# Convolution row combinations moved to VectorE, one row phase used uncombined with even and odd rows apart

**Profiler page.** The page is one execution under the profiler, slowest core; times in us unless marked ns, Lnnn a source line. Parts: engine busy times, 40 slices in busy tenths (PEclk is TensorE's granted clock), DMA queues, the critical chain, the costliest instruction groups (busy, mean ns, idle before and its releaser), DMA issues.

```text
span 525.7 us, 9521 instructions; the slowest of 8 cores (520.1 to 525.7 us)
## 1 busy us (share of the span) xinstructions
PE 443.1 (84%) x2854; PEld 290.4 (55%) x2854; DVE 337.5 (64%) x704; ACT 295.5 (56%) x702; POOL 179.0 (34%) x270
## 2 busy tenths in 40 slices
PE   6778689467987899989999999999999883578993
PEld 3678678456833444545545445444455431478993
DVE  3999379256586778867777677687796241234552
ACT  3515223111264776686887768876777881325662
POOL 4584734611242421123411224221222124034543
PEclk9998999788999999999999999999999996588998
DMA  8752320232020033400134200239600003415110
GB/s 209 220 179 89 130 89 1 47 74 50 4 53 0 15 72 68 139 1 1 36 73 98 88 1 16 59 71 236 119 3 1 0 20 99 120 39 120 35 33 26
DMA packets 22275, 35.92 MB, mean 68 GB/s; under 512 B 6027, under 2 KB 17196, under 8 KB 21522
## 3 DMA queue, kind: packets, MB, share of 16 engines
q1 hardware_dynamic: 20818, 32.23, 24.3%
q0 software_dynamic: 1408, 3.09, 2.1%
HBM read 23.36 MB, written 6.30 MB: 56 GB/s over the span
## 4 chain that ended last, share of the span: by engine, by line
PE 28%; issue 6%; ACT 5%; SPq 5%; DVE 5%; POOL 3%; another core or an unknown queue 1%; DMA 1%; ACTq 0%; DVEq 0%; POOLq 0%
PE ring L675 15%; PE CV L675 6%; PE O L675 6%; SPq L609 5%; ACT P L1078 3%; DVE rm L1311 2%; POOL out L1745 1%; DMA stack_second<-parts 1%; DVE tok_rows L1353 1%; DVE sums L1325 1%; PE CV L868 1%; ACT P L1110 0%; POOL rmp L1595 0%; ACT qk L1047 0%
## 5 line engine op out<-in xcount | busy, mean ns | idle before, releaser
L1311 DVE TENSOR_REDUCE rm<-ring 120x1 f32<-120x360 f32 x384 | 182.7, 526 | 45.6 <-PE ring L675 42.2
L1078 ACT ACTIVATE P<-ring 120x360 f32<-120x360 f32 x384 | 152.7, 476 | 46.6 <-PE ring L675 45.8
L675 PE MATMUL ring<-big 128*120 128x360 bf16 (+1 forms) x384 | 101.1, 333 | 19.6 <-DVE rm L1311 8.7
L675 PE MATMUL ring<-stack_second 96*120 96x360 bf16 (+1 forms) x384 | 97.9, 329 | 4.4 <-ACT P L1078 1.9
L675 PEld LDWEIGHTS ring<-big 128*120 128x120 bf16 (+1 forms) x384 | 49.2, 134 | 60.9 <-issue 28.1
L675 PEld LDWEIGHTS ring<-stack_second 96*120 96x120 bf16 (+1 forms) x384 | 47.7, 132 | 51.0 <-issue 31.7
L675 PE MATMUL ring<-x_parts,wch 128*128 128x360 f32 x196 | 60.3, 380 | 8.3 <-DVE x_parts L1227 8.2
L1595 POOL CAST rmp<-rm 120x6 bf16<-120x6 f32 x96 | 20.3, 212 | 130.7 <-DVE rm L1320 100.2
L516 POOL TENSOR_TENSOR turned<-raw 128x1140 f32<-128x1140 f32 x15 | 37.9, 2524 | 42.4 <-DVE x_parts L1227 29.2
L1227 DVE TENSOR_TENSOR x_parts<-turned,x_parts 128x1140 fp32r<-128x1140 f32 x16 | 34.4, 2148 | 27.2 <-ACT x_parts L1015 26.4
L675 PEld LDWEIGHTS ring<-x_parts,wch 128*128 128x128 f32 x196 | 39.6, 209 | 11.4 <-DVE x_parts L1227 9.5
(11 more groups left out here) (160 smaller groups left out, 589.7 us busy)
## 6 DMA issues: line engine op xcount, KB each, us to landing
raw<-x SPq DMA_DIRECT2D x5, 1140.0 KB, 7.1
big<-parts SPq DMA_DIRECT2D x96, 45.0 KB, 2.1
stack_second<-parts SPq DMA_DIRECT2D x96, 45.0 KB, 2.1
w<-c_w SPq DMA_DIRECT2D x16, 256.0 KB, 3.9
big<-w_conv SPq DMA_DIRECT2D x6, 448.0 KB, 9.3
tile_rows<-sorted_rows SPq DMA_DIRECT2D x5, 483.8 KB, 6.6
sorted_rows<-c_empty SPq DMA_DIRECT2D x1, 1935.0 KB, 16.6
sorted_rows<-c_empty SPq DMA_DIRECT2D x1, 1209.4 KB, 20.6
```

What stands on the lines that cost most here:

```text
L675: return nc.tensor.matmul(out_ap, lhsT, rhs, start=start, stop=stop, skip_group_check=True, **kw)
L1078: nc.scalar.activation(P[n % NP][:, j % 2, :], half(use)[0:KB, :], ACT.Exp, scale=SCALE).then_inc(read[slot(use)], 1)
L1311: nc.vector.tensor_reduce(rm[u % 2][:, n // 2, n % 2:n % 2 + 1], half(use)[0:KB, :], AX.X, ALU.max).then_inc(read[slot(use)], 1)
```

**Timings so far.**

| | us |
|---|---|
| median of 3 runs (lowest, highest) | 527.94 (527.42, 533.47) |
| the profiled execution | 527.59 |
| its span, slowest core (all cores) | 525.7 (520.1 to 525.7) |
| busy: PE, weight load, DVE, ACT, POOL | 443.1, 290.4, 337.5, 295.5, 179.0 |
| mean granted TensorE clock, die 0, die 1 | 0.934, 0.939 |

**Reference program.**

```python
# x (16, 128, 60, 108); the layer tables are cut
feat = unfold(x, 7, 7, stride 3, 3, pad 3, 3)          # (16, 20 * 36, 128 * 49)
h = einsum('blc,hc->blh', feat, L0_tok_W) + L0_tok_b   # a 7x7 convolution, stride 3: 720 tokens of 128
h = h + attn0(layernorm(h))      # 8 heads of 16, position factors on q and k, softmax, out projection
# the last layer: attention, then one expert of 8 for each token
q, k, v = (layernorm(h) @ Wq + bq, ... @ Wk + bk, ... @ Wv + bv)
o = softmax(q k^T / 4) v @ Wo + bo
t = layernorm(x + o)
probs = softmax(t @ gate_W + gate_b)
out = (gelu(t @ W1[idx] + b1[idx]) @ W2[idx] + b2[idx]) * max(probs)      # idx = argmax(probs)
h = h + out
```

**Patch.** The even and the odd rows of each row phase are laid out apart, loaded by a transfer of their own and kept in separate blocks of `raw`. Phase 2 is not combined any more: its even rows (11 with the zero row above) and its odd rows are used as they are, each for two groups of weights and two sums. Phase 1 and phase 0 keep 3 and 4 kinds. So an image has 9 kinds, and two of them have 14 taps: 77 taps instead of 70, and 2 x 77 x 3 = 462 products. The row combinations and the weight sums that GpSimd made are now made by VectorE (`combine`, `sum_weights`), and GpSimd has none left. Each kind runs through its taps pass by pass (high x high, low weights, low rows), and waits for the low rows only ahead of the third pass. The places of the first chain and of the first maxima, the order of the loads and the first kinds' warm-up are set anew. In the diff, a removed function that stands above is cut to its first line.

```diff
 HROWS = HO // 2
 XCOLS = (WI + 2 * PAD) // STRIDE
 XROW = STRIDE * XCOLS
 ROWS_IN = HI // STRIDE
+PROWS = HROWS + 1
+ODD, EVEN = 0, 1
 KINDS = (
-    (1, 0, (1, -1), 0, 0), (1, 2, (1, -1), 1, 3), (1, 1, None, 2, 1),
-    (2, 0, (1, -1), 3, 0), (2, 2, (1, -1), 4, 3), (2, 1, None, 5, 1),
-    (0, 1, (2, 1), 6, 1), (0, 2, (1, -1), 7, 2), (0, 0, (2, -1), 8, 0), (0, 3, (1, -1), 9, 3),
+    (2, (EVEN, 0), None, PROWS, ((0, 0, 0), (1, 3, 1))), (2, (ODD, 0), None, HROWS, ((1, 0, 0), (0, 3, 0))),
+    (1, (EVEN, 0), (ODD, 0, -1), HROWS, ((2, 0, 0),)), (1, (EVEN, 1), (ODD, 0, -1), HROWS, ((3, 3, 0),)),
+    (1, (ODD, 0), None, HROWS, ((4, 1, 0),)),
+    (0, (ODD, 0), (EVEN, 1, 1), HROWS, ((5, 1, 0),)), (0, (EVEN, 1), (ODD, 0, -1), HROWS, ((6, 2, 0),)),
+    (0, (EVEN, 0), (EVEN, 1, -1), HROWS, ((7, 0, 0),)), (0, (ODD, 1), (ODD, 0, -1), HROWS, ((8, 3, 0),)),
 )
+LOAD_KINDS = ((0, 2), (2, 5), (5, 9))
 NK = len(KINDS)
-LOAD_KINDS = ((0, 3), (3, 6), (6, NK))
-RAW_PHASES = (1, 2, 0)
+RAW_PHASES = (2, 1, 0)
 SUMS = 4
 X_BUFFERS, T_BUFFERS = 3, 2
-KH_ORDER = (1, 4, 2, 5, 0, 3, 6)
-WARM = (2, 3, 3)
-IMAGE_TAPS = NK * KH
+KH_ORDER = (2, 5, 1, 4, 0, 3, 6)
+WGROUPS = 1 + max(w for _, _, _, _, feeds in KINDS for w, _, _ in feeds)
+PHASE0_W = WGROUPS - 4
+WARM = (5, 4)
+TAPS_OF = tuple(KH * len(feeds) for _, _, _, _, feeds in KINDS)
+IMAGE_TAPS = sum(TAPS_OF)
 CONV_TAPS = B * IMAGE_TAPS
 LAST_KIND = B * NK - 1
...
-def first_of_sum(k):
-    return not any(KINDS[n][4] == KINDS[k % NK][4] for n in range(k % NK))
+def sums_of_kind(k):
+    return [acc for _, acc, _ in KINDS[k % NK][4]]
+def first_of_sum(k, acc):
+    return not any(acc in sums_of_kind(n) for n in range(k % NK))
 def last_of_sum(k):
-    return not any(KINDS[n][4] == KINDS[k % NK][4] for n in range(k % NK + 1, NK))
+    return k % NK >= NK - SUMS
+def new_weights(k):
+    used = {w for n in range(k) for w, _, _ in KINDS[n][4]}
+    return [w for w, _, _ in KINDS[k][4] if w not in used]
...
+FIRST_AT = {"mean.0": 3, "mean.1": 3, "var.0": 7, "var.1": 9, "q.0": 12, "qp.0": 12, "k.0": 13, "kp.0": 14,
+            "q.1": 16, "qp.1": 17, "k.1": 18, "kp.1": 19, "v.0": 21, "v.1": 23}
+CONSTS_AT = IMAGE_TAPS + 2
+MAX0_AT, MAX0_TAPS, MAX0_FIRST = IMAGE_TAPS + 28, 44, 36
 ROWS_AFTER = 12
...
-        def rows_from(n, k, first, half=None):
...
+        def rows_from(n, parity, first, rows):
+            return raw[:, n % 2, parity, first:first + rows, :]
+        def turned_of(k):
+            return turned[:, turned_no(k) % T_BUFFERS, :, :]
+        def source(k):
+            _, _, (parity, first), other, rows, _ = kind_of(k)
+            return rows_from(load_no(k), parity, first, rows) if other is None else turned_of(k)
+        def x_part(k, part):
+            return x_parts[:, k % X_BUFFERS, part, 0:kind_of(k)[4], :]
         def wait_rows(eng, k):
-            n = load_no(k)
...
+            n, (_, _, (parity, _), other, _, _) = load_no(k), kind_of(k)
+            for p in sorted({parity, *(other or (parity,))[0:1]}):
+                eng.wait_ge(raw_in[n % 2][p], 16 * (n // 2 + 1))
         def wait_kind(eng, k):
-            m, _, _, _, _, acc = kind_of(k)
-            use = f"conv{m}.{acc}"
             if last_of_sum(k):
+                use = f"conv{k // NK}.{sums_of_kind(k)[0]}"
                 eng.wait_ge(full[slot(use)], filled(use))
             else:
                 eng.wait_ge(kind_done, sum(not last_of_sum(n) for n in range(k + 1)))
...
-            def load_rows(n, half=None):
+            def load_rows(n, parity):
                 m, p = divmod(n, len(RAW_PHASES))
-                if n >= 2:
+                if n >= 2 and parity == EVEN:
                     last = (n - 2) // len(RAW_PHASES) * NK + LOAD_KINDS[(n - 2) % len(RAW_PHASES)][1] - 1
                     if KINDS[last % NK][2] is None:
                         sp.wait_ge(x_split, last + 1)
                     else:
-                        sp.wait_ge(x_turned, turned_no(last))
-                r0, r1 = (0, ROWS_IN) if half is None else (half * (ROWS_IN // 2), (half + 1) * (ROWS_IN // 2))
-                sp.dma_start(raw[:, n % 2, 1 + r0:1 + r1, :], x[m, :, RAW_PHASES[p], r0:r1, :]).then_inc(
-                    first_in[half] if n == 0 else raw_in[n % 2], 16)
+                        sp.wait_ge(x_turned, turned_no(last + 1))
+                first = 1 if parity == EVEN else 0
+                sp.dma_start(raw[:, n % 2, parity, first:first + HROWS, :], x[m, :, RAW_PHASES[p], parity, :, :]).then_inc(
+                    raw_in[n % 2][parity], 16)
             def load_weights(g):
                 sp.dma_start(raw_group(g), w_conv[:, KH * g:KH * (g + 1), :]).then_inc(w_in[g], 16)
...
-            load_rows(0, 0)
-            load_rows(0, 1)
+            load_rows(0, EVEN)
             load_weights(0)
             load_weights(1)
-            sp.wait_ge(first_in[1], 16)
-            load_rows(1)
+            load_rows(0, ODD)
+            sp.wait_ge(raw_in[0][EVEN], 16)
+            load_rows(1, EVEN)
+            load_rows(1, ODD)
             sp.wait_ge(w_in[0], 16)
-            for g in range(2, KH):
-                load_weights(g)
-            load_rows(2)
+            load_weights(2)
+            load_weights(3)
+            sp.wait_ge(w_in[1], 16)
+            load_weights(4)
+            load_weights(6)
+            load_weights(5)
+            load_rows(2, EVEN)
+            load_rows(2, ODD)
             for name in FIRST_LOADS:
                 sp.dma_start(K[name][:], consts[name]).then_inc(first_loaded, 16)
             for n in range(3, B * len(RAW_PHASES) - 1):
-                load_rows(n)
+                load_rows(n, EVEN)
+                load_rows(n, ODD)
             for name in LOADS:
                 if name not in FIRST_LOADS:
                     sp.dma_start(K[name][:], consts[name]).then_inc(rest_loaded, 16)
-            load_rows(B * len(RAW_PHASES) - 1)
+            load_rows(B * len(RAW_PHASES) - 1, EVEN)
+            load_rows(B * len(RAW_PHASES) - 1, ODD)
...
-            def conv_tap(k, kw):
...
+            def conv_tap(k, tap):
+                m, _, _, _, _, feeds = kind_of(k)
+                def product(weights, part, n, first=False, last=False):
+                    feed, at = divmod(n, KH)
+                    w, acc, row = feeds[feed]
+                    col = at % STRIDE * XCOLS + at // STRIDE
+                    return mm(half(f"conv{m}.{acc}").rearrange("p (r w) -> p r w", w=WO), weights[:, KH * w + at, :],
+                              x_part(k, part)[:, row:row + HROWS, col:col + WO], start=first, stop=last)
+                passes, each = ((wch, 0), (wcl, 0), (wch, 1)), KH * len(feeds)
+                for n in range(len(passes) * tap, len(passes) * (tap + 1)):
+                    p, n = divmod(n, each)
+                    w, acc, _ = feeds[n // KH]
+                    starts = p == 0 and n % KH == 0 and first_of_sum(k, acc)
+                    if p == 0 and n == 0:
+                        pe.wait_ge(x_high, k + 1)
+                    if p == 2 and n == 0:
+                        pe.wait_ge(x_split, k + 1)
+                    if m == 0 and p < 2 and n % KH == 0 and w in new_weights(k):
+                        pe.wait_ge((w_high, w_split)[p], w + 1)
+                    if starts:
+                        free(f"conv{m}.{acc}")
+                    weights, part = passes[p]
+                    ends = p == 2 and n == each - 1
+                    last = product(weights, part, n, first=starts, last=(ends and last_of_sum(k)))
+                    if ends:
+                        last.then_inc(full[slot(f"conv{m}.{acc}")] if last_of_sum(k) else kind_done, 1)
...
+                        pe.wait_ge(w_in[0], 16)
                     for _ in range(count):
                         mm(BANKS["O"][:, 0, 0:HL], sq[:, 0:C], sq[:, 0:HL])
             warm_up()
             pe.wait_ge(cleared, CLEARED)
             for t in range(CONV_TAPS):
-                conv_tap(*divmod(t, KH))
+                conv_tap(*tap_of(t))
...
                     wait_kind(act, k - X_BUFFERS)
                 if kind_of(k)[3] is None:
                     wait_rows(act, k)
-                elif k:
...
                 else:
-                    last = nc.scalar.activation(x_part(k, 0), source(k), ACT.Copy)
-                last.then_inc(x_high, 1)
+                    act.wait_ge(x_turned, turned_no(k + 1))
+                nc.scalar.activation(x_part(k, 0), source(k), ACT.Copy).then_inc(x_high, 1)
             def high_weights(w):
                 g, scale = W_SOURCE[w]
-                if w in (2, 5):
-                    act.wait_ge(w_added, w // 3 + 1)
-                elif w in (6, 7):
-                    act.wait_ge(w_summed, w - 4)
+                if scale != 1.0:
+                    act.wait_ge(w_summed, w - PHASE0_W + 2)
+                elif w == 4:
+                    act.wait_ge(w_added, 1)
                 else:
                     act.wait_ge(w_in[g], 16)
```

(180 more changed lines are left out.)

78 lines of the change are left out of this document (5 added, 73 removed).

**Forecast.** The prediction took TensorE in the convolution to wait on VectorE's low rows, slowed by GpSimd. Convolution 8 us earlier (-13 us to the maxima, +5.1 us behind), perhaps 10: 527.9 - 9 = 519 us; stated 518.7 us, range 512 to 526.

**After the run.** The edit saved 5.0% of the run time.

| | before | after |
|---|---|---|
| median of 4 runs, us (lowest, highest) | 530.27 (527.42, 533.47) | 503.68 (502.55, 508.3) |
| ratio, 95% interval | | 0.9496 (0.9397 to 0.9595) |
| the profiled execution, us | 527.59 | 502.55 |
| its span: slowest core, mean of the cores | 525.7, 522.8 | 500.5, 496.3 |
| busy: PE, DVE, ACT, POOL | 443.1, 337.5, 295.5, 179.0 | 442.3, 327.9, 292.5, 135.1 |

The change makes the kernel 5.0% faster, 26.6 us by the medians, where 9 us were forecast.

The account below looks back on a forecast made before the run.

Parts of the forecast that it names:

- The last part: Convolution from the first maximum on: 147 products instead of 117, +5.1 us; perhaps 2 us less through fewer waits.
- The clock: Last part of the convolution: no term for a changed clock; products were priced at 0.17 us each.
- The chain part: First image's end to first maximum: chain starts 9 us earlier, sheds slow steps; maxima start near 88 us, -13 us.
- First image: Start of the convolution: VectorE needs 34 us, stays ahead of TensorE's 39.3 us; products end at 51 to 53 us, 9 us earlier.
- The added products: Convolution on TensorE: 42 more products at 0.17 us each, +7.1 us.
- What follows passes it on: Attention and expert stages behind the convolution: untouched, they pass on nearly all of its gain, 527.9 - 9 = 519 us.
- The rival that I named: Second image: VectorE delivers rows too late, exposing 7.1 us of products plus waits, 536 us; no chance of its own given.

**Why the prediction was wrong.**

The forecast was 518.7 us in a range of 512 to 526 us, and 503.68 us was measured. The direction was right; the convolution gained 27.1 us, about three times the forecast. The main cause of the measured outcome is that TensorE's idle time in the convolution went from 29 us to 7 us, and with it most of its time at the lower clock. Two changes of different kind did most of it. TensorE is no longer kept waiting by 36 score products packed too densely between the convolution's products: spreading them out in the otherwise unchanged kernel before ends the convolution 11.6 us earlier. And it is no longer kept waiting for rows that GpSimd made while slowing VectorE: moving that work to VectorE in the kernel before ends it 7.2 us earlier.

The convolution has three parts: the first image's products; the chain part from their end to the first score product, in which the first image is normalised and projected between products of the second image; and the last part, in which 36 score products stand between the remaining products. VectorE reduces each score product to a row maximum; these products are called the maxima below. Times of parts are medians of the eight cores.

- **The last part, forecast 5.1 us longer for its 30 more products, perhaps 2 us less with fewer waits: it became 6.9 us shorter. This is the step that failed most.** Of the 19 us that the forecast of the convolution was off, 12 us lie here. It priced the added products and left the waits nearly as they were. But in the kernel before TensorE waited 8.2 us there for PSUM banks of the maxima. They were issued at 1.2 for a tap, VectorE takes them in order behind the low rows, the low rows need a buffer that a kind's end sets free, and the four banks run full before that end. Spreading the 36 maxima over 38 taps instead of 30 in the otherwise unchanged kernel before took this part from 42.5 to 30.5 us, and the kernel from 530.9 to 519.6 us. The change spreads them over 44 taps. With 38 taps instead of 44 the changed kernel takes 5.0 us longer in this part. The number, `MAX0_TAPS` from 30 to 44, is in the change, and I read it as a new place for the old work.

- **The clock, which the prediction put at nothing in this part.** Only 6.3 of the 12.0 us that the spread saved are waits. The other 5.7 us are busy time for the same products. Before, each core's last part has three stretches in which products start 0.30 us apart instead of 0.17 us, two of them behind waits for the maxima, and the granted clock of the part is 0.77; with the maxima spread there is one stretch and the clock is 0.91. After the change it is 0.93, and TensorE is busy for 34.1 us with 147 products and the maxima, where it was busy for 34.4 us with 117 and the maxima.

- **The chain part, forecast 36 us from the first image's end to the first maximum: it took 29.4 us instead of 40.4 us.** I moved the chain by the time that the first image gains and took only 4 us for its own slow steps. That is 7 us of the miss. Before, the second image's first low rows wait 7.91 us on VectorE (second fence) for a combination that GpSimd makes only after a memset of 4.89 us (first fence), and the chain stands behind them in VectorE's order:

```profile
54.00 4.89 POOL L1579 MEMSET big<- 32x5760 bf16 x1 [2.46 <-DVE wcl L1234]
59.36 2.22 POOL L516 TENSOR_TENSOR turned<-raw 128x1140 f32<-128x1140 f32 x1 [0.47 <-POOL big L1579]
```

```profile
62.92 2.21 DVE L1227 TENSOR_TENSOR x_parts<-turned,x_parts 128x1140 fp32r<-128x1140 f32 x1 [7.91 <-ACT x_parts L1015]
```

  Moving only the engine in the kernel before cuts this part to 35.2 us. The rest, to 29.4 us, came with the new kinds and the chain's new places; 1.5 us of it are 9 products that no longer stand in this part, and the remainder was not taken apart.

- **First image, forecast 9 us earlier: nearly right.** I said that VectorE alone, at 1.33 us for a low row or a combination, needs 34 us and stays ahead of TensorE, and that the first image's products end at 51 to 53 us instead of 60.7 us. VectorE was busy for 34.0 us there, and the products end at 50.7 us, in 40.0 us for 231 products at the full clock. 1.3 us of this came from an earlier start, which the forecast did not have. That the low rows had been slowed by GpSimd is shown twice: with the combinations put back on GpSimd the changed kernel's low rows take 1.95 us and the convolution ends 11.1 us later, and with 16 GpSimd multiplications that nobody needs beside the first image that image takes 51.8 us instead of 40.0 us. In the trace before, one such pair reads

```profile
19.57 2.80 POOL L516 TENSOR_TENSOR turned<-raw 128x1140 f32<-128x1140 f32 x1 [0.18 <-POOL turned L516]
...
20.26 3.31 DVE L1227 TENSOR_TENSOR x_parts<-raw,x_parts 128x1140 fp32r<-128x1140 f32 x1
```

  VectorE's operation, which needs 1.33 us alone, ends at 23.57 us, 1.20 us after GpSimd's ended at 22.37 us, as if it had stood still while GpSimd ran. The page "SBUF — State Buffer" of the Trainium skill, section "Who interferes with whom", says that a VectorE instruction with two inputs in SBUF contends with a GpSimd instruction that reads SBUF, that the ports they share are an exclusive lock, and that the order of issue decides who is blocked. The trace agrees: the 3.31 us are the 2.11 us that GpSimd's operation still ran, and then 1.20 us.

- **The added products, 42 at 0.17 us or 7.1 us: right for the first image, the only part where it can be read off.** There 231 products take 40.0 us without a gap, 0.17 us each. The kernel carries the other 21 as well and still gained.

- **What follows passes it on: right.** 380.8 us lay behind the convolution before and 379.3 us after. The rival that I named, VectorE too late in the second image with 536 us, did not come: VectorE is busy 27.0 of the last part's 36 us, and TensorE waits 0.9 us for it.

The sum, by where the last product of the convolution ends: the engine alone -7.2 us, the spread alone -11.6 us, both together -18.0 us, and the new kinds with their start and the chain's places -9.1 us net of their 7.1 us of products. The whole is -27.1 us. The parts depend on the order in which they are taken: taking the engine away from the changed kernel costs 11.1 us. The last 9.1 us were not divided: which of the uncombined phase, the start, the passes and the chain's places gave them stays open.

**What to carry to other kernels.**

When two streams share an in-order engine, look in the waits at what the engine stood behind, and not only at what it did: here one constant, how many reductions are issued for a tap, was worth more than moving 18 operations to a faster engine. Treat every scheduling constant in a diff as a change of its own, and size it by the stage's waits and by the granted clock behind them: here the time at the lower clock was worth nearly as much as the waits themselves. And when a helper engine's operation overlaps a main engine's, compare the same operation with and without a neighbour before you call the helper free.

**What the runs showed of the hardware that was not expected.**

GpSimd work of no use to anybody slowed VectorE as useful work did. 16 multiplications of 128x720 elements, 2.12 us each, lengthened the first image by 11.8 us; the six combinations and three weight sums put back on GpSimd lengthened it by 6.2 us. Low rows of 128x1140 elements went from 1.35 to 2.13 us beside the multiplications on average. The blocking is exact: in the first 60 us of three traces (the kernel before, the changed kernel with its combinations back on GpSimd, and the one with the multiplications), all 137 low rows of this size that began while a two-input GpSimd operation had more than 0.2 us left ended 1.19 to 1.22 us after it, whether they took 1.47 us or 3.82 us in all. So what such an operation costs can be read off as the rest of its neighbour's time.
